# The product behind attention as seven half-size products

## The diff under test

`attn_out` takes half of the tokens (12 tiles), half of the 16 blocks and half of the 1024 columns at a time. Seven products of such halves replace the eight; five of them use a sum or difference of two halves of `o_t`, five one of two halves of `wvo`, and GpSimd forms these sums. Every product is added to, or taken from, one or two quarters of `h`, which stays in SBUF as 24 tiles into which `y` was loaded: VectorE does this straight from PSUM, one bank for each of 84 groups. The loops are written out over 168 steps of 12 matmuls. The first eight weight sums are loaded, summed and split during the first steps of attention, and the first eight steps' tiles of `o_t` are loaded at attention's end. `k_t` becomes the place of the first three tiles of `h`, which `ffn` reads without a load. In `tok_down` some buffers share memory with those of the new stage, the two query folds are placed between the matmul blocks of the tile, and one ScalarE item of one step comes later.

```diff
-        w2_hi = mem.sb("w2_hi", [P, 4, DM], F32R)
-        w2_lo = mem.sb("w2_lo", [P, 4, DM], F32R)
+        w2_hi, w2_lo = (x[:].rearrange("p (n c) w -> p n (c w)", c=2) for x in (ow.first_hi, ow.first_lo))
         assert KM * W == TOKP
         wa = k_t[:].rearrange("p (n w) -> p n w", n=KM)
-        w2n = [mem.sb(f"w2n{i}", [P, KM, P]) for i in range(2)]
+        w2n = [ox.all[:, 2 * i:2 * i + 2, :].rearrange("p c (n w) -> p (c n) w", w=P) for i in range(2)]
...
                             ws.split_hi(act, n)
-                if isinstance(k, int) and k == 0 and m == CENTRE_AT:
-                    spread()
...
                 late = f is not None and first(f[0], 1)
-                if f is not None and not late:
-                    fold_q(f, 0)
...
                     for n in range(4):
-                        if n == 2 and f is not None and not late:
-                            fold_q(f, 1)
+                        if n % 2 == 1 and f is not None and not late:
+                            fold_q(f, n // 2)
...
-                if late:
+                if late or (s is None and f is not None):
                     fold_q(f, 0)
-                if late or (s is None and f is not None):
                     fold_q(f, 1)
...
+        def early(k, m, at):
+            return m - at if isinstance(k, int) and k == 0 and 0 <= m - at < ow.KB else None
...
+                if early(k, m, 6) is not None and early(k, m, 6) < 4:
+                    ow.load(sp, 4 + early(k, m, 6))
...
+            for s in range(ox.SLOTS):
+                for b in range(2):
+                    sp.wait_ge(o_stored[b], 16 * N // 4)
+                ox.load(sp, s)
...
+                if early(k, m, 5) is not None:
+                    ow.split_hi(act, early(k, m, 5))
...
+                if early(k, m, 6) is not None:
+                    ow.split_lo(dve, early(k, m, 6))
...
+                if early(k, m, 5) is not None:
+                    ow.add(pool, early(k, m, 5))
...
+class OutWeights:
+    SLOTS, EARLY, KB = 14, 8, 8
+    def __init__(self, nc, mem, ring, source):
+        self.nc, self.source = nc, source
+        self.raw = [r[:, 512 * i:512 * i + 512] for r in ring for i in range(2)]
+        self.first_hi = mem.sb("s_hi", [P, self.EARLY, 512], F32R)
+        self.first_lo = mem.sb("s_lo", [P, self.EARLY, 512], F32R)
+        self.hi = [self.first_hi[:, i, :] for i in range(self.EARLY)]
+        self.lo = [self.first_lo[:, i, :] for i in range(self.EARLY)]
...
+    def load(self, sp, q):
+        for k, (kh, nh) in zip(self.of[q], OUT_SEVEN[q // self.KB].b):
+            old = self.slots.before(k)
+            if old is not None:
+                sp.wait_ge(self.lo_done, old + 1)
+            sp.dma_start(self.raw[self.slots.slot(k)],
+                         self.source[:, self.KB * kh + q % self.KB, 512 * nh:512 * nh + 512]
+                         ).then_inc(self.w_in[self.slots.slot(k)], 16)
+    def add(self, pool, q):
+        if q in self.sums:
+            self.landed(pool, q)
+            self.nc.gpsimd.tensor_tensor(self.at(q), self.at(q), self.at(q, 1),
+                                         OUT_SEVEN[q // self.KB].op_b).then_inc(self.sum_done, 1)
+    def split_hi(self, act, q):
+        if q in self.sums:
+            act.wait_ge(self.sum_done, self.sums.index(q) + 1)
+        else:
+            self.landed(act, q)
+        old = q - self.SLOTS
+        if old >= 0:
+            act.wait_ge(self.used, 24 * (old // self.KB) + 22 + old % self.KB // 4 + 1)
+        self.nc.scalar.activation(self.hi[self.slot(q)], self.at(q), ACT.Copy).then_inc(self.hi_done, 1)
+    def split_lo(self, dve, q):
+        dve.wait_ge(self.hi_done, q + 1)
+        self.nc.vector.tensor_tensor(self.lo[self.slot(q)], self.at(q), self.hi[self.slot(q)],
+                                     ALU.subtract).then_inc(self.lo_done, 1)
+    def wait(self, pe, q):
+        pe.wait_ge(self.lo_done, q + 1)
...
+class OutRaw:
+    SLOTS, PAIR = 8, TILES // 2
+    def __init__(self, nc, mem, source):
+        self.nc, self.source = nc, source
+        self.all = mem.sb("raw", [P, self.SLOTS, 512])
+        self.raw = [self.all[:, i, :].rearrange("p (k n) -> p k n", n=P) for i in range(self.SLOTS)]
...
+    def load(self, sp, s):
+        i, pr, half = self.place(s)
+        for k, (mh, kh) in zip(self.of[s], OUT_SEVEN[i].a):
+            old = self.slots.before(k)
+            if old is not None:
+                if old[1] == 1:
+                    sp.wait_ge(self.both_done, self.sums.index(old[0]) + 1)
+                else:
+                    sp.wait_ge(self.lo_done, old[0] + 1)
+            at, t = 8 * kh + 4 * half, self.tile(mh, pr)
+            sp.dma_start(self.raw[self.slots.slot(k)], self.source[:, at:at + 4, P * t:P * t + P]
+                         ).then_inc(self.raw_in[self.slots.slot(k)], 16)
+OUT_SEVEN = [
+    Product([(0, 0)], [(0, 1), (1, 1)], [(0, 1, ADD), (1, 1, ADD)], minus_b=True),
+    Product([(1, 1)], [(1, 0), (0, 0)], [(0, 0, ADD), (1, 0, ADD)], minus_b=True),
+    Product([(1, 0), (1, 1)], [(0, 0)], [(1, 0, ADD), (1, 1, SUB_)]),
+    Product([(0, 0), (1, 1)], [(0, 0), (1, 1)], [(0, 0, ADD), (1, 1, ADD)]),
+    Product([(1, 0), (0, 0)], [(0, 0), (0, 1)], [(1, 1, ADD)], minus_a=True),
+    Product([(0, 0), (0, 1)], [(1, 1)], [(0, 0, SUB_), (0, 1, ADD)]),
+    Product([(0, 1), (1, 1)], [(1, 0), (1, 1)], [(0, 0, ADD)], minus_a=True),
+]
...
+def attn_out(nc, d, ow, ox, wf, tiles, h_in):
+    NT, NB = 5, 8
     with ExitStack() as ctx:
         mem = Memory(nc, ctx, "out")
-        w_hi = mem.sb("w_hi", [P, PAIRS, DM], F32R)
-        w_lo = mem.sb("w_lo", [P, PAIRS, DM], F32R)
-        wvo.into([(w_hi[:, n, :], w_lo[:, n, :], None) for n in range(PAIRS)])
-        raw = [mem.sb(f"raw{c}", [P, CH, P]) for c in range(NC)]
-        x_hi = [mem.sb(f"x_hi{c}", [P, CH, P], F32R) for c in range(NC)]
-        x_lo = [mem.sb(f"x_lo{c}", [P, CH, P], F32R) for c in range(NC)]
-        y = [mem.sb(f"y{i}", [P, DM]) for i in range(2)]
-        h = [mem.sb(f"h{i}", [P, DM]) for i in range(2)]
-        ps_h = [mem.ps(f"ps_h{i}", [P, DM]) for i in range(2)]
-        raw_in = mem.sems("raw_in", NC)
-        y_in = mem.sems("y_in", 2)
+        ow.more(mem)
+        c_t = tiles + [mem.sb(f"c_t{i}", [P, DM])[:] for i in range(len(tiles), TILES)]
+        t_hi = [mem.sb(f"t_hi{i}", [P, 4, P], F32R) for i in range(NT)]
+        t_lo = [mem.sb(f"t_lo{i}", [P, 4, P], F32R) for i in range(NT)]
+        ps = [mem.ps(f"ps{i}", [P, 512]) for i in range(NB)]
+        y_in = mem.sems("y_in", 4)
         hi_done = mem.sem("hi_done")
-        lo_done = mem.sem("lo_done")
-        x_used = mem.sem("x_used")
-        h_done = mem.sem("h_done")
-        h_stored = mem.sems("h_stored", 2)
+        taken = mem.sem("taken")
+        h_stored = mem.sem("h_stored")
         block = ctx.enter_context(nc.Block())
-        DEPTH = 1
+        STEPS, PAIR, KB = ox.steps, ox.PAIR, ow.KB
+        GROUPS_ = STEPS // 2
+        BEHIND = 6
+        splits = {}
+        for q in range(KB, ow.total):
+            p, kk = q // KB, q % KB
+            at = 24 * (p - 1) + 3 + 3 * kk if kk < 6 else 24 * p + 1
+            splits.setdefault(at, []).append(q)
+        loads = {}
+        for at, qs in splits.items():
+            loads.setdefault(max(0, at - 3), []).extend(qs)
+        adds = {}
+        for at, qs in splits.items():
+            adds.setdefault(max(0, at - 1), []).extend(qs)
+        FINAL_HIGH, FINAL_LOW = 4, 6
         @block.sync
         def _(sp):
-            def body(k, m):
-                s = stage(k, m, 0, 2, TILES)
-                if s is not None:
-                    load(s)
-                s = stage(k, m, 1, 2, TILES)
-                if s is not None:
-                    t, b, kb = s
-                    sp.wait_ge(h_done, t + 1)
-                    sp.dma_start(d["h"][t], h[b][:]).then_inc(h_stored[b], 16)
...
+            def load_y(pr, nh):
+                for mh in range(2):
+                    t = ox.tile(mh, pr)
+                    sp.dma_start(c_t[t][:, 512 * nh:512 * nh + 512],
+                                 d["y"][t, :, 512 * nh:512 * nh + 512]).then_inc(y_in[2 * nh + pr % 2], 16)
+            def store(final, mh, pr):
+                t = ox.tile(mh, pr)
+                sp.wait_ge(taken, PAIR * final + pr + 1)
+                sp.dma_start(d["h"][t], c_t[t]).then_inc(h_stored, 16)
+            for s in range(STEPS):
+                i, pr, half = ox.place(s)
+                if s >= ox.SLOTS:
+                    ox.load(sp, s)
+                if i < 2 and half == 0:
+                    load_y(pr, 1 - i)
+                for q in loads.get(s, ()):
+                    ow.load(sp, q)
+                if i == FINAL_HIGH + 1 and half == 1:
+                    store(FINAL_HIGH, 1, pr)
+                if i == FINAL_LOW and half == 1 and pr >= 7:
+                    store(FINAL_LOW, 0, pr - 7)
+                if s == STEPS - 14:
```

(115 more changed lines are left out.)

63 lines of the change are left out of this document (27 added, 36 removed).

## The computation

```python
h = _L0_tok_ref(x, w1, w2, ln_pre_w, ln_post_w)         # 32 x 94 tokens x 1024
h = h + _L0_attn_ref(_layernorm(h), wq_a, q_a_ln_w, wq_b, wkv_a, kv_a_ln_w, wkv_b, wo)
h = h + _L0_ffn_ref(_layernorm(h), base_W, base_b, router_W, router_b, A, B, expert_map)
return h
...
# ...
out = jnp.einsum('bhqk,bkhd->bqhd', attn, v).reshape(B, S, H * VD)
return out @ wo.T
```

## Where the time went without the edit

| | |
|---|---|
| median of 3 runs | 2593.61 us (2593.51 to 2594.55) |
| profiled execution | 2587.67 us |
| its span in the profile | 2586.0 us |
| mean granted clock of TensorE | 0.974 of full speed |
| TensorE busy | 2431.7 us (94%) |
| VectorE / ScalarE / GpSimd busy | 1635.5 / 1187.8 / 1000.5 us |
| HBM traffic over the span | 311.8 MB, 121 GB/s |

### Profiler output for the unedited kernel

One profiled execution on the slowest core, in us unless ns is written; L12 is line 12 of the kernel. 1 busy time (PEld: TensorE's weight loads), 2 busy tenths in 40 slices (PEclk: granted clock), 3 DMA queues, 4 the chain that ended last, 5 costly groups with the idle time before them and its releaser, 6 DMA issues. The chain is left out here.

```text
span 2586.0 us, 45893 instructions
## 1 busy us (share of the span) xinstructions
PE 2431.7 (94%) x15004; PEld 2111.5 (82%) x15004; DVE 1635.5 (63%) x3318; ACT 1187.8 (46%) x3624; POOL 1000.5 (39%) x852
## 2 busy tenths in 40 slices
PE   8999999986899988999999999799999997999998
PEld 6888878865566658999999999688888885899998
DVE  8875587894366657888888898511111113777775
ACT  5664444441345548999999999511111111111110
POOL 5764676772023226667666767100000001011110
PEclk9999999998899999999999999899999998999999
DMA  7654587676466541111111111533333333212211
GB/s 249 201 173 142 184 257 244 209 229 226 136 197 201 194 149 67 46 44 47 40 47 43 47 45 39 198 113 98 97 97 97 97 97 102 69 66 73 75 65 49
DMA packets 202314, 313.61 MB, mean 121 GB/s; under 512 B 20784, under 2 KB 157488, under 8 KB 202032
## 3 DMA queue, kind: packets, MB, share of 16 engines
q1 hardware_dynamic: 194256, 282.54, 34.2%
q0 software_dynamic: 7184, 25.69, 2.5%
q10 hardware_dynamic: 720, 3.67, 0.4%
HBM read 230.05 MB, written 81.79 MB: 121 GB/s over the span
## 5 line engine op out<-in xcount | busy, mean ns | idle before, releaser
L1871 POOL TENSOR_TENSOR ffn_res<-shared_h,ffn_bias 128x1024 f32<-128x1024 f32 x24 | 60.3, 2516 | 852.4 <-DMA ffn_bias<-base_b 555.9
L1512 ACT ACTIVATE attn_prob<-attn_prob,attn_bias 94x94 f32<-94x94 f32 x1024 | 366.9, 361 | 43.4 <-DVE attn_bias L1589 42.0
L740 PE MATMUL up_ps<-up_t_lo,up_s_hi 128*128 128x502 f32 (+1 forms) x840 | 333.5, 397 | 23.2 <-DVE up_t_lo L655 23.1
L741 PE MATMUL up_ps<-up_t_hi,up_s_lo 128*128 128x502 f32 (+1 forms) x840 | 329.8, 393 | 0.0
L742 PE MATMUL up_ps<-up_t_hi,up_s_hi 128*128 128x502 f32 (+1 forms) x840 | 329.0, 392 | 0.0
L1721 DVE TENSOR_TENSOR out_x_lo<-out_raw,out_x_hi 128x512 fp32r<-128x512 f32 x96 | 66.5, 692 | 399.3 <-ACT out_x_hi L1706 399.3
L506 POOL TENSOR_TENSOR up_both<-up_raw 128x502 f32<-128x502 f32 (+1 forms) x150 | 240.3, 1606 | 118.3 <-DVE up_t_lo L655 84.9
L1706 ACT ACTIVATE out_x_hi<-out_raw 128x512 fp32r<-128x512 f32 x96 | 60.6, 632 | 434.7 <-PE out_ps_h L243 284.5
L1628 POOL TENSOR_TENSOR attn_prob<-attn_prob,attn_share 94x752 f32<-94x752 f32 x128 | 184.6, 1442 | 179.5 <-DVE attn_share L1597 179.5
L243 PE MATMUL out_ps_h<-out_w_hi,out_x_lo 128*128 128x512 f32 x768 | 238.1, 391 | 11.2 <-DVE out_w_lo L228 11.2
L243 PE MATMUL out_ps_h<-out_w_lo,out_x_hi 128*128 128x512 f32 x768 | 237.3, 390 | 0.0
(11 more groups left out here) (227 smaller groups left out, 5760.5 us busy)
## 6 DMA issues: line engine op xcount, KB each, us to landing
up_raw<-x_f SPq DMA_DIRECT2D x240, 251.0 KB, 3.4
up_w_raw<-w SPq DMA_DIRECT2D x120, 256.0 KB, 4.1
up_raw<-x_f SPq DMA_DIRECT2D x120, 250.0 KB, 3.7
out_raw<-o_t SPq DMA_DIRECT2D x96, 256.0 KB, 4.3
o_t<-attn_o_t SPq DMA_DIRECT2D x128, 188.0 KB, 1.9
shared_ring<-wo SPq DMA_DIRECT2D x32, 512.0 KB, 6.6
y<-down_y POOLq DMA_DIRECT2D x24, 512.0 KB, 3.4
out_y<-y SPq DMA_DIRECT2D x24, 512.0 KB, 5.7
```

The source lines that it names most:

```text
L740: nc.tensor.matmul(o, sh, tl, start=(kk == 0), stop=False)
L741: nc.tensor.matmul(o, sl, th, start=False, stop=False)
L1512: last = nc.scalar.activation(prob[u % NPR][0:SEQ, h, part], prob[u % NPR][0:SEQ, h, part], ACT.Exp, bias=bias[u % 2][0:SEQ, n:n + 1], sca ...
```

## Measured

Change in run time: -2.9%.

The changed kernel takes 2515.39 us (median of 4 runs, 2514.70 to 2515.87) against 2593.56 us (4 runs) before: a ratio of 0.9706, 95% interval 0.9695 to 0.9718, 78.2 us less. The profiled execution took 2515.87 us, its span is 2514.2 us, 71.8 us less than the span before. The other 6 us of the difference lie in no trace: the profiled execution before took 2587.67 us, 6 us less than the median before.

The account below looks back on a forecast made before the run. TensorE was taken to bound the kernel's end. From 2593.6 us: 66 less for matmuls, 6 start seam, 2 end, 3 folds; 3 more for attention, 15 feeding: 2534.6, say 2535 us, range 2518 to 2570.

Parts of the forecast that it names:

- 288 x 0.228 = 66 us: Changed stage: seven products instead of eight leave 2,016 matmuls of 0.228 us, 460 us, which is 66 us less.
- a new stationary operand at every matmul is free: Changed stage: new weights at each matmul cost nothing extra, as the first stage's seven-product scheme takes 0.231 us each.
- 15 us lost to the feeding: Changed stage: load, sum, copy and remainder must fit a 10.9 us slot round; 15 us lost at 265 GB/s.
- The seam before the stage: Start of changed stage: early weights and tiles shorten the 8.9 us wait and half-speed matmuls, about 6 us less.
- Attention: Attention: eight early weight splits on ScalarE, 90% busy there, may cost about 3 us.
- The folds: Second stage: moved query folds may win about 3 us of the 6.7 us wait.
- The end: Before the feed-forward transpose: the 11.0 us gap loses about 2 us, the way of h through memory.
- The forecast's slow case: Changed stage: slot rounds over 12.7 us instead of 10.9, stage 535 us, kernel near 2600 us; chance of slower 0.04.

Follow-up runs that it names:

- the run with the feeding alone: Changed kernel without the two low-part matmuls in the changed stage (low parts still made, only high x high summed): 2460.02 us, one run.

## Looking back

### Why the kernel got faster, and by more than forecast

**The main cause.** Seven half-size products instead of eight leave 2,016 matmuls of 512 columns where there were 2,304, and TensorE, which sets the end in this stage, goes through them at the same pace (0.2267 us each where nothing holds it): the stage went from 528.2 to 462.6 us, 65.6 us of the 71.8 by which the traced span fell. With eight plain products in the new stage's own machinery it took 524.7 us again. On the whole kernel seven instead of eight are worth 56 us (2515.4 against 2571.1 us), since attention pays for the early sums and other parts scatter; the new arrangement around them, the moved folds included, is worth about 20 us by itself (2571.1 against 2591.4 us before). The forecast took 288 x 0.228 = 66 us from the pace of the stage before, and that step held. So did the step that a new stationary operand at every matmul is free; the stage before had already made 2,304 weight loads for its 2,304 matmuls.

**The step that failed: 15 us lost to the feeding.** The forecast saw that the tile loads, GpSimd's sums, ScalarE's copies and VectorE's remainders would nearly fill the time that TensorE leaves them, and then charged 15 us for being near, by the 23.1 us of such waits in the first stage. The traffic was as estimated (forecast 265 GB/s, traced 264), and so was the nearness: with two thirds of the matmuls left out the stage still took 402 us, at a DMA share of 1.00. But 402 is less than the 457 us of the matmuls, and the two run side by side. TensorE waited once in 168 steps after it had begun, for 1.9 us, and that one wait was for a tile whose load stood behind four weight loads for the next stage. Against eight plain products the whole of sums and double loads cost 3.2 us, and in another kernel with the same code in this stage TensorE did not wait at all and the stage took 458.7 us. So the term measured 0 to 4 us. The first stage's 23.1 us was the wrong row to take it from: 11.6 of it is the one wait before its first matmul, which in the changed stage is counted with the seam. With two of the eight slots taken away the stage took 16.7 us more; the loss that the forecast named begins there.

**The seam before the stage: forecast 6 us less, measured none.** First tiles and weights do lie in SBUF earlier. But the first matmul still came 9.1 us after attention (before: 8.9), since all engines cross a barrier, and the DMA queue's engine spent 5.6 us issuing eight tile loads in front of it. With six of the eight slots in use, and so six loads there, the wait was 6.6 us; with two loads there it was 7.0. The half-speed matmuls behind the wait, which the forecast hoped to be rid of, are still there: the first 8 stand 0.43 us apart, where before it were 11, which is worth 0.6 us.

**Attention: forecast 3 us more, measured 8.** The forecast priced the eight early weight sums and splits at ScalarE, the fullest engine by its average, and put the sums on GpSimd at nothing. Each 128x512 sum takes GpSimd 1.3 us, and in the 40 us where the sums stand it was busy 37.0 us, while TensorE got through 357 matmuls instead of 416. With all of this work moved into the changed stage attention took 670.5 us instead of 680.0; with eight plain products, whose early weights are copied and split but not summed, it took 674.7. So about 4 us belong to copies and splits, near the forecast, and about 5 to the sums and their second loads. That GpSimd is the engine that made the sums dear is read from its busy time and was not tested by itself. Moved out of attention, the time came back in the changed stage as waiting; the kernel took 2518.5 us, so the early start gained next to nothing.

**The folds: forecast 3 us, measured 6 to 11.** One wait of 6.7 us went to 0.7 as forecast. Besides that, eight short waits at the fold matmuls, 11.8 us in all, became three that make 0.7 us, though waits for the same output at the next folds rose from 3.1 to 12.7 us. Together that is 7.5 us less waiting. With only the old order of the folds and of one ScalarE item put back the second stage took 329.1 us instead of 318.3, and the kernel 2524.3 us; 7.4 us of this are the same waits, and the rest goes with a lower granted clock (0.94 against 0.96) whose cause is open.

**The end: forecast 2 us, measured 6, and not where the forecast had it.** The way of `h` through memory did cost about 2 us: VectorE begins on the first tile of `ffn` 4.2 us behind the last matmul instead of 6.5. But GpSimd's sums of `h` and the bias, which begin when the bias lands, now start just ahead of VectorE's normalisation of the tile instead of just behind it, and beside them the normalisation took 2.73 us instead of 0.81. Before, then after:

```profile
2187.40 0.81 DVE L1974 TENSOR_SCALAR ffn_xn<-shared_h,ffn_vec 128x1024 f32<-128x1024 f32 x1
...
2188.39 3.31 POOL L1871 TENSOR_TENSOR ffn_res<-shared_h,ffn_bias 128x1024 f32<-128x1024 f32 x1 [555.90 <-DMA ffn_bias<-base_b]
```

```profile
2119.04 8.53 POOL L2026 TENSOR_TENSOR ffn_res<-shared_k_t,ffn_bias 128x1024 f32<-128x1024 f32 x3 [20.33 <-DMA ffn_bias<-base_b]
2119.20 2.73 DVE L2129 TENSOR_SCALAR ffn_xn<-shared_k_t,ffn_vec 128x1024 f32<-128x1024 f32 x1
```

So the first transposes of `ffn` come only 0.4 us sooner. The other 5.5 us lie in `ffn`, which is the same code. Of them 2.2 us are at its start, where the first product stands 10.0 us behind the transposes instead of 12.2. The rest is as large as the scatter of this stage (390.2 to 395.5 us over the kernels run) and was not traced to a cause.

**The starting point.** The forecast took its sum from the timed median, 2593.6 us, and its terms from an execution that took 2587.67 us. These 6 us are part of the 78.2 and of no trace. In the later comparisons the kernel before took 2586.8 to 2597.2 us; what differs between its executions stays open.

In numbers: 15 us too much for the feeding, 4 us too little for the end, 3 us for the folds and 2 us of scatter in the first stage make 24 us; 6 us for the seam and 5 us for attention stood against it. That is 13 us, and with the 6 us of the starting point the 19 us between the sum, 2534.6 us, and the measured 2515.4. That the sum missed by no more is in part luck, since its errors in the seam and in attention offset others. The range was too narrow on the fast side: it ended at 2518 us, while the sum with no loss to the feeding and nothing better than forecast elsewhere is already 2519.6. The forecast's slow case, a stage of 535 us, adds up to 2595 us and not quite to the 2600 that it named; nothing like it was seen.

### What to carry to other kernels

Price the helpers of a bound engine by what they take alone, stretch by stretch. Here they took 402 us against 457 in all, and 55 to 66 us against 65 in each product with sums, and with eight slots between them and the bound engine they cost it 0 to 4 us; with six slots they cost 17 more. Look too at what else stands in the same DMA queue, since the one wait inside the stage came from there. Work that is put into an earlier stage to start a later one sooner has to be priced on every engine it touches, in the stretch where it stands, for the engine with room on average may have none there. Loads issued ahead of a barrier can hold it by their issue time, which can be all that they win; here more than six in front of it cost 2 us.

### What the runs showed of the hardware

The time from issue to landing of a 256 KB tile load (median) rises with the traffic and with the loads under way, which these runs do not separate: 3.0 us in the stage with eight plain products (173 GB/s), 4.1 us with six slots (256 GB/s), 5.0 us in the changed kernel (264 GB/s), 5.3 us in the run with the feeding alone (300 GB/s). A ring one quarter shorter therefore costs less than its length says.

VectorE's remainder of the same 128x512 tile took 951 ns on average in the changed stage, where GpSimd forms sums, and 691 ns with eight plain products, where GpSimd is idle. The lines are those of the changed kernel and of the one with eight products (busy us, mean ns):

```profile
L1886 DVE TENSOR_TENSOR out_t_lo<-early_raw,out_t_hi 128x512 fp32r<-128x512 f32 x168 | 159.1, 951 | 151.1 <-ACT out_t_hi L1865 150.2
```

```profile
L1887 DVE TENSOR_TENSOR out_t_lo<-early_raw,out_t_hi 128x512 fp32r<-128x512 f32 x192 | 132.3, 691 | 263.5 <-ACT out_t_hi L1866 263.5
```

The median is 692 ns in both; single instructions of the changed kernel took up to 1,824 ns. In its trace the 71 remainders beside which no GpSimd instruction runs took 688 ns on average and at most 695; the 97 that overlap one took 1,144. So it is GpSimd's work and not the heavier DMA traffic that lengthens them. The Trainium skill, "GPSIMD Engine Reference", Specifications, says that GpSimd shares its SBUF interfaces with VectorE, with contention where a VectorE instruction has two inputs in SBUF. This subtraction has two, and the traces agree.
